# Layer 1 cross attention: negated maxima kept in one first row and copied by ScalarE, round 0's maxima taken by head, and one rest tile for rounds 1 to 3

### What does this kernel compute?

```python
ci = rms_norm(hidden_states, ln_post_cross_w)
cq = heads(ci @ cq_w, NH, CHD)                 # 16 heads x 100 queries x 8
ckv = encoder_outputs @ ckv_w
ck, cv = jnp.split(ckv, 2, axis=-1)            # 16 heads x 1444 keys x 8
...
scores = jnp.einsum('bhqd,bhkd->bhqk', q * scale, k)
p = jax.nn.softmax(scores, axis=-1)            # subtracts each row's maximum
cctx = jnp.einsum('bhqk,bhkd->bhqd', p, v)
hidden_states = hidden_states + cctx @ cdense_w
```

### What was edited?

- The negated maxima stand in row 0 alone of the query operand. The key operand's three stacked parts move down by one block of 8 rows, so that rows 0 to 7 of each head's block hold ones.
- Round 0 takes its maxima by head: four tiles of 100 columns in place of three of 128. The rest tile covers rounds 1 to 3 (a sum of three matmuls) and stands behind round 1's full tiles. Pieces: 42 in place of 39; 16 of them ahead of the first tile in place of 15.
- Each column of negated maxima is transposed to a single row (1 x 100 or 1 x 128), and a round's rest is transposed with it. ScalarE copies the row of 400 into the query operand; for rounds 1 to 3 it does so behind the four exponentials of a step. VectorE's additions are gone.
- GpSimd's scalings get a second factor of 1.0, its rest tile comes behind round 1's queries, and two load semaphores are merged.

```diff
-AHEAD1 = CHUNKS + 3
 STEP1 = 4
+AHEAD1 = NP * QUADS + STEP1
-ROWS1 = [(0, u) for u in range(FULL1)] + [(None, FULL1)] + [(r, u) for r in range(1, ROUNDS) for u in range(FULL1)]
+ROWS1 = ([(0, g) for g in range(QUADS)] + [(1, u) for u in range(FULL1)] + [(None, FULL1)]
+         + [(r, u) for r in range(2, ROUNDS) for u in range(FULL1)])
...
+REST_DONE = NP * (NEG_REST + 1)
...
         def pieces_by(t):
-            return min(PIECES1, AHEAD1 + NP * (t // STEP1) + min(NP, t % STEP1 + 1))
+            ahead = REST_DONE - AHEAD1
+            if t < ahead:
+                return AHEAD1 + t + 1
+            return min(PIECES1, REST_DONE + NP * ((t - ahead) // STEP1) + min(NP, (t - ahead) % STEP1 + 1))
...
-                    row, of = HQ * g + n * CHD1, HQ * g + r * CHD1
+                    row, of = HQ * g + (n + 1) * CHD1, HQ * g + r * CHD1
...
                 if r is None:
-                    for q in range(ROUNDS):
+                    for q in range(1, ROUNDS):
                         last = pe.matmul(ps[:, j, 0:k1 - k0], qrest[:, q, :], kst[:, q, k0:k1],
-                                         start=q == 0, stop=q == ROUNDS - 1)
+                                         start=q == 1, stop=q == ROUNDS - 1)
+                elif r == 0:
+                    last = pe.matmul(ps[0:S, j, 0:k1 - k0], qf[:, 0, u * S:(u + 1) * S], kst[:, 0, k0:k1],
+                                     start=True, stop=True)
...
-                for i in range(count):
-                    last = pe.transpose(ps[0:HQ, 7, i * P:(i + 1) * P], negs[:, first + i, :], ident[:, :])
...
+                    for g in range(QUADS):
+                        last = pe.transpose(ps[0:1, 7, g * S:(g + 1) * S], negs[0:S, g:g + 1], ident[0:S, 0:S])
+                else:
+                    for i in range(FULL1):
+                        last = pe.transpose(ps[0:1, 7, i * P:(i + 1) * P], negs[:, NEG_AT[r] + i:NEG_AT[r] + i + 1],
+                                            ident[:, :])
+                    rest = HQ * r
+                    last = pe.transpose(ps[0:1, 7, FULL1 * P:QUADS * S], negs[rest:rest + REST1, NEG_REST:NEG_REST + 1],
+                                        ident[rest:rest + REST1, rest:rest + REST1])
...
                 if c == 0:
-                    pe.wait_ge(b["q_z"], r + 4)
+                    pe.wait_ge(b["neg_r"], r + 1)
...
-            s1_piece(LAST1[0] + 1)
+            for n in range(LAST1[0] + 1, LAST1[0] + 1 + NP):
+                s1_piece(n)
             neg1(0)
-            for n in range(LAST1[0] + 2, AHEAD1 - 1):
+            for n in range(LAST1[0] + 1 + NP, AHEAD1):
                 s1_piece(n)
-            neg1_rest()
-            s1_piece(AHEAD1 - 1)
...
+            def neg1_out(r):
+                act.wait_ge(b["neg_t"], r + 1)
+                if r > 0:
+                    act.wait_ge(b["q_p"], 4 if r == 1 else 4 + r)
+                act.activation(qf[0:1, r, :], ps[0:1, 7, 0:QUADS * S], ACT.Copy).then_inc(b["neg_r"], 1)
...
+            neg1_out(0)
             for p_ in range(STEPS1 + 1):
                 if p_ < STEPS1:
                     for t in range(STEP1 * p_, STEP1 * (p_ + 1)):
                         p1_exp(t)
+                    if p_ in NEG_STEP:
+                        neg1_out(NEG_STEP[p_])
...
-                dve.tensor_tensor(qf[0:HQ, r, 0:w], ps[0:HQ, 7, 0:w], qf[0:HQ, r, 0:w].bitcast(FP32), ALU.add)\
-                   .then_inc(b["q_z"], 1)
...
-                dve.tensor_tensor(qf[0:HQ, :, FULL1 * P:QUADS * S], rest,
-                                  qf[0:HQ, :, FULL1 * P:QUADS * S].bitcast(FP32), ALU.add).then_inc(b["q_z"], 1)
```

More of the change, by code:

```diff
@@ L69 @@
 REST_SLOT = 2 * QUADS - 1
-MAX_ROW = 3 * CHD1
 FULL1 = QUADS * S // P
 REST1 = QUADS * S - FULL1 * P
-ROWS1 = [(0, u) for u in range(FULL1)] + [(None, FULL1)] + [(r, u) for r in range(1, ROUNDS) for u in range(FULL1)]
+ROWS1 = ([(0, g) for g in range(QUADS)] + [(1, u) for u in range(FULL1)] + [(None, FULL1)]
+         + [(r, u) for r in range(2, ROUNDS) for u in range(FULL1)])
 PIECES1 = NP * len(ROWS1)
-FIRST1 = [0] + [FULL1 + 1 + (r - 1) * FULL1 for r in range(1, ROUNDS)]
-LAST1 = [NP * (first + FULL1) - 1 for first in FIRST1]
+NEG_REST = QUADS + FULL1
+NEG_AT = [0, QUADS, NEG_REST + 1, NEG_REST + 1 + FULL1]
+LAST1 = [NP * QUADS - 1] + [NP * (QUADS + r * FULL1 + (r > 1)) - 1 for r in range(1, ROUNDS)]
+REST_DONE = NP * (NEG_REST + 1)
 DEN_ROW = [HQ // 2 + r if r < ROUNDS // 2 else r - ROUNDS // 2 for r in range(ROUNDS)]
@@ L205, in build_layers @@
         densel = flat[:, 8816:8816 + 2 * P].rearrange("p (r n) -> p r n", r=2)
-        negs = diag[:, :, :].rearrange("p u k -> p (u k)").rearrange("p (n c) -> p n c", c=HQ)
+        negs = diag[:, 0, 0:NEG_AT[-1] + FULL1]
         cqs = rbc[:, 0:ROUNDS * S]
@@ L238, in build_layers @@
             "x", "consts", "pos", "ctxT", "wq", "wk0", "mask", "ctx", "wv0", "wo", "w12", "qkv", "rot", "d1", "l1att", "kst0", "kst1", "kst2", "kst3",
-            "mem", "gate", "gu", "down"]}
+            "mem", "gu", "down"]}
         consts = sem("consts")
@@ L246, in build_layers @@
         DENSE = ["q0", "o0", "f1", "f2", "qk", "rt", "vt", "d1", "cq", "cd", "gu", "dn",
-                 "qm", "mc", "g2", "g3"]
+                 "qm", "mc", "gt"]
         mm = {n: sem(f"{n}_mm") for n in DENSE}
@@ L255, in build_layers @@
         A1 = {n: sem(f"a1_{n}") for n in ["q_z", "q_p", "s_mm", "smax", "nmax", "neg_t", "st_mm", "p_exp", "pv_mm",
-                                          "pv_cp", "u_ok", "den_mm", "o_ev", "made"]}
+                                          "pv_cp", "u_ok", "den_mm", "o_ev", "made", "neg_r"]}
         k_mm, k_hi, k_fin, k_one, cv_mm, cv_ok = (sem(n) for n in ("k_mm", "k_hi", "k_fin", "k_one", "cv_mm", "cv_ok"))
@@ L326, in build_layers @@
         for r in range(1, ROUNDS):
-            done = next(t for t in range(TILES1) if pieces_by(t) > LAST1[r])
+            last = REST_DONE - 1 if r == 1 else LAST1[r]
+            done = next(t for t in range(TILES1) if pieces_by(t) > last)
             NEG_STEP[done // STEP1 + 1] = r
@@ L366, in _ @@
                 ld(wmemT[:, l, :], ins["wmemT"][l], "mem")
-                ld(wgate[:, l, :, :], ins["wgate"][l], "gate")
+                ld(wgate[:, l, :, :], ins["wgate"][l], "mem")
             sp.wait_ge(A0["t_mm"], len(UNITS0) * CHUNKS)
@@ L679, in sa_transposes @@
                 last.then_inc(sa_t, 1)
-            pe.wait_ge(load["mem"], 64)
-            pe.wait_ge(load["gate"], 32)
+            pe.wait_ge(load["mem"], 96)
             pe.wait_ge(cv_ok, 2)
@@ L739, in s1_piece @@
                     pe.wait_ge(load["kst0"], 16 * 3 * QUADS)
-                elif r is None and j == 0:
+                elif r == 1 and u == 0 and j == 0:
                     pe.wait_ge(b["q_p"], 4)
@@ L743, in s1_piece @@
                         pe.wait_ge(load[f"kst{q}"], 16 * 3 * QUADS)
-                elif r is not None and r > 0 and u == 0 and j == 0:
+                elif r is None and j == 0:
+                    pe.wait_ge(b["q_p"], 5)
+                elif r is not None and r > 1 and u == 0 and j == 0:
                     pe.wait_ge(b["q_p"], 4 + r)
@@ L754, in s1_piece @@
                 last.then_inc(b["s_mm"], 1)
-            def neg1_rows(first, count):
-                for i in range(count):
-                    last = pe.transpose(ps[0:HQ, 7, i * P:(i + 1) * P], negs[:, first + i, :], ident[:, :])
-                last.then_inc(b["neg_t"], 1)
             def neg1(r):
                 pe.wait_ge(b["nmax"], 1 if r == 0 else r + 2)
+                wait(pe, b["neg_r"], r)
                 if r == 0:
                     pe.wait_ge(fold_ok, 2)
[L767 to L772, removed]
+                    for g in range(QUADS):
[7 more added lines that the diff above has]
+                                        ident[rest:rest + REST1, rest:rest + REST1])
+                last.then_inc(b["neg_t"], 1)
             def st1_tile(t):
@@ L969, in _ @@
                     pe.matmul(ps[:, 5 + 2 * m, 0:S], wgate[:, l - 2, 2, m * P:(m + 1) * P], oT, start=False, stop=True)\
-                      .then_inc(mm[f"g{l}"], 1)
+                      .then_inc(mm["gt"], 1)
                 for c in range(C):
@@ L1213, in _ @@
                 for m in range(C):
-                    act.wait_ge(mm[f"g{l}"], m + 1)
+                    act.wait_ge(mm["gt"], C * (l - 2) + m + 1)
                     act.activation(gate[:, m, :], ps[:, 5 + 2 * m, 0:S], ACT.Sigmoid, bias=vcol(f"b{l}", m))\
-                       .then_inc(ev[f"g{l}"], 1)
+                       .then_inc(ev["gt"], 1)
             table(ACT.Sqrt)
@@ L1463, in s1_max @@
                 dve.wait_ge(b["s_mm"], n + 1)
-                dve.tensor_reduce(negmin3[:, slot1(n), j:j + 1], ps[:, j, 0:k1 - k0], AX.X, ALU.max)\
+                rows = S if r == 0 else P
+                dve.tensor_reduce(negmin3[0:rows, slot1(n), j:j + 1], ps[0:rows, j, 0:k1 - k0], AX.X, ALU.max)\
```

(31 more changed lines are left out.)

### What does the profiler show before the change?

One profiled execution on the slowest core, in us unless ns is written; L12 is line 12 of the kernel. 1 busy time (PEld: TensorE's weight loads), 2 busy tenths in 40 slices (PEclk: granted clock), 3 DMA queues, 4 the chain that ended last, 5 costly groups with the idle time before them and its releaser, 6 DMA issues.

```text
span 223.4 us, 4226 instructions; the slowest of 8 cores (221.8 to 223.4 us)
## 1 busy us (share of the span) xinstructions
PE 210.0 (94%) x1623; PEld 170.2 (76%) x1623; DVE 130.5 (58%) x337; ACT 123.0 (55%) x274; POOL 32.1 (14%) x46
## 2 busy tenths in 40 slices
PE   7998989999999999999999999999999799999892
PEld 6996678879979878888997587567777557858491
DVE  0359976669759747325046919897881403255663
ACT  3363776636658856434453953066687643054943
POOL 3027800020000230076000004700000000000000
PEclk9999999999999999999999999999999999999998
DMA  4994899940000000012445552896000000000000
GB/s 95 279 240 40 302 344 333 321 160 1 0 3 0 0 0 3 0 45 35 69 68 68 65 73 29 263 299 198 3 0 3 4 0 0 4 0 0 0 3 18
DMA packets 9238, 18.82 MB, mean 84 GB/s; under 512 B 1946, under 2 KB 6530, under 8 KB 8706
## 3 DMA queue, kind: packets, MB, share of 16 engines
q1 hardware_dynamic: 9218, 18.55, 31.2%
HBM read 16.22 MB, written 0.10 MB: 73 GB/s over the span
## 4 chain that ended last, share of the span: by engine, by line
PE 74%; DVE 17%; ACT 5%; issue 2%; POOL 0%; DVEq 0%; ACTq 0%; POOLq 0%
PE ps L533 11%; PE ps L510 7%; PE ps L519 7%; PE ps L441 5%; PE ps L786 5%; DVE negmin L1464 5%; PE ps L856 4%; PE ps L800 4%; DVE wide L1332 3%; PE ps L471 3%; PE ps L873 2%; PE ps L752 2%; PE ps L937 2%; PE ps L916 2%; PE ps L616 2%
## 5 line engine op out<-in xcount | busy, mean ns | idle before, releaser
L533 PE MATMUL ps<-pt,split 128*128 128x384 f32 (+5 forms) x144 | 35.9, 363 | 0.8 <-DVE pt L1353 0.8
L1065 ACT ACTIVATE pt<-ps 128x384 fp32r<-128x384 f32 (+5 forms) x48 | 23.6, 501 | 22.3 <-PE ps L519 22.2
L1353 DVE TENSOR_TENSOR pt<-ps,pt 128x384 fp32r<-128x384 f32 (+5 forms) x48 | 27.1, 569 | 11.7 <-ACT pt L1065 11.4
L510 PE MATMUL ps<-split,qr 128*128 128x512 f32 (+3 forms) x117 | 32.3, 401 | 1.0 <-DVE split L1306 0.4
L1172 ACT ACTIVATE wide<-ps 128x400 f32<-128x400 f32 (+1 forms) x48 | 20.8, 504 | 15.3 <-PE ps L786 15.3
L1332 DVE CUSTOM_DVE_ANT_0 wide<-ps,bias 128x512 f32<-128x512 f32 (+3 forms) x39 | 24.6, 654 | 6.3 <-PE ps L510 6.2
L533 PEld LDWEIGHTS ps<-pt,split 128*128 128x128 f32 (+1 forms) x144 | 24.0, 189 | 4.6 <-DVE pt L1353 2.4
L519 PE MATMUL ps<-ident,wide 128*128 128x128 f32 (+1 forms) x156 | 25.0, 273 | 0.7 <-ACT wide L1058 0.7
L1464 DVE TENSOR_REDUCE negmin<-ps 128x1 f32<-128x512 f32 (+1 forms) x39 | 23.1, 649 | 3.8 <-PE ps L752 3.3
L519 PEld LDWEIGHTS ps<-ident,wide 128*128 128x128 f32 (+1 forms) x156 | 19.3, 137 | 5.4 <-issue 1.4
L510 PEld LDWEIGHTS ps<-split,qr 128*128 128x128 f32 (+1 forms) x117 | 19.7, 185 | 4.7 <-issue 1.5
(11 more groups left out here) (235 smaller groups left out, 333.8 us busy)
## 6 DMA issues: line engine op xcount, KB each, us to landing
early<-in_gu SPq DMA_DIRECT2D x4, 688.0 KB, 8.9
early<-in_w SPq DMA_DIRECT2D x2, 1024.0 KB, 14.2
wqkv<-in_qkv SPq DMA_DIRECT2D x2, 768.0 KB, 16.1
split<-bias SPq DMA_DIRECT2D x32, 45.1 KB
early<-in_down SPq DMA_DIRECT2D x2, 640.0 KB, 11.7
early<-in_wq SPq DMA_DIRECT2D x1, 1024.0 KB, 7.4
early<-in_wo SPq DMA_DIRECT2D x1, 1024.0 KB, 11.9
wgate<-in_wgate SPq DMA_DIRECT2D x2, 512.0 KB, 11.0
```

The costliest lines, as they stand in the source:

```text
L510: last = pe.matmul(dst, w[:, col:col + m], v[:, k0:k1], start=i == 0, stop=i == 2)
L533: last = pe.matmul(ps[:, 6, 0:w], lh[0:kr, c, :], rh[0:kr, tt % RING, 0:w], start=c == 0 and i == 0, stop=c == CHUNKS - 1 and i == 2)
L1065: act.activation(pthi[0:kr, tt % RING, 0:w], ps[0:kr, 3 + tt % RING, 0:w], ACT.Copy).then_inc(a["pt_hi"], 1)
L1353: dve.tensor_tensor(ptlo[0:kr, tt % RING, 0:w], ps[0:kr, 3 + tt % RING, 0:w], pthi[0:kr, tt % RING, 0:w].bitcast(FP32), ALU.subtract).then ...
```

### How fast was the old version?

| what | value |
|---|---|
| median of three executions | 225.14 us (225.06 to 226.42) |
| span of the profiled execution, slowest core | 223.4 us (all cores: 221.8 to 223.4) |
| granted TensorE clock, all cores | 0.990 to 0.998 |
| TensorE busy | 210.0 us, 94% |
| VectorE busy | 130.5 us, 58% |
| ScalarE busy | 123.0 us, 55% |
| GpSimd busy | 32.1 us, 14% |

### Faster or slower?

The kernel now needs 0.67% more time.

| | before | after |
|---|---|---|
| time, median | 225.43 us (four executions) | 226.98 us (four executions) |
| ratio to before | | 1.0067, 95% interval 1.0044 to 1.0091 |
| span of the profiled execution, slowest core | 223.4 us | 225.1 us |
| granted TensorE clock, all cores | 0.990 to 0.998 | 0.991 to 0.999 |

A forecast was written before the change was run, and what follows sets the result against it. VectorE's maxima were taken to bound the kernel until the first exponential tile, TensorE from there. The terms -0.85 + 1.85 - 0.3 + 0.3 - 0.2 = +0.8 us gave 225.9 us, range 224.2 to 227.2.

The forecast's parts named there:

- Ahead of tile 0: Before the first exponential tile: twelve maxima instead of nine, then about 1.5 us more; first tile 0.85 us earlier.
- The rest tile moved between the tiles: Between tiles 0 and 11: TensorE issues 17 score matmuls instead of nine, eight more at 0.23 us, 1.85 us more.
- VectorE's extra maxima run beside it: Between tiles 0 and 11: VectorE's added maxima overlap TensorE's added score matmuls; no time of their own in the sum.
- TensorE bounds the kernel from tile 0 on: From the first exponential tile on: TensorE leads the chain, with gaps before a new round; no separate size.
- The change of round: At rounds 1 and 2 the copy's wait roughly replaces the old one of some 0.5 us; round 3 adds 0.3 us.
- fewer waits and a cheaper hand-over: Two savings in the sum: 0.3 us for less waiting for maxima, 0.2 us for a cheaper hand-over at round 2.
- the 0.3 us which the forecast had put there: At round 3, where there was no wait before: ScalarE's added copy delays a step by perhaps 0.3 us.
- The strongest way to the other side: Extra score matmuls fall into TensorE's waits for maxima, all of the 0.85 us stays; about 223.9 us, no chance given.

### Why was the prediction right about the range, and too low by a microsecond?

The forecast was 225.9 us, the sum +0.8; measured were 226.98 us, and +1.5. Of the 1.1 us between the two times 0.3 is the old kernel's median, 225.14 us then and 225.43 with one more execution. The main cause of the slowdown: between tile 0 and tile 8 the changed kernel took 6.30 us where the old one took 4.20, 2.10 us more, against 1.02 us gained ahead of tile 0. Half of the 2.10 us are six rest-tile matmuls (1.10 us, which went when they were left out), the other half VectorE's two more maxima (0.99 us). The second cause is the change of round, 0.85 us more over three of them, of which 0.74 went when VectorE copied the rows of rounds 1 to 3 in place of ScalarE; and 0.29 us less at the end. Two things came in the forecast's favour by luck: 0.17 us more than forecast were gained ahead of tile 0, and for the 0.29 us it had no term.

- **Ahead of tile 0.** Forecast: twelve maxima instead of nine, then a shorter way to the tile, 0.85 us earlier. Measured: twelve maxima in 6.90 us, ScalarE's copy of the row 0.494 us in its own record (the later ones 0.477) where the forecast had put 0.43, tile 0 1.02 us earlier. The mechanism was right. One row of 400 costs ScalarE nearly as much as 128 rows of 400 (0.477 and 0.504 us). The Trainium skill, "ScalarE: Activation LUTs", section "What ACT_TABLE_LOAD costs", gives 186 ns and 0.833 ns a column for an activation of 128 partitions with immediate operands; an estimate by it for 400 columns is 519 ns, and the trace agrees within a tenth, for the single row too.
- **The rest tile moved between the tiles.** Forecast: eight more score matmuls there at 0.23 us, 1.85 us, on the engine that sets the pace, and VectorE's maxima beside it. Measured: 2.10 us, all of it before tile 8. With the rest tile cut from three matmuls a piece to one, 1.10 us of it went, so six of the eight cost 0.18 us each; with the rest tile's maxima cut to 64 columns (0.22 us instead of 0.58) nothing went, as VectorE then idled for TensorE. The direction was right, and the term was 0.25 too small because of its other part, the two more pieces. The Trainium skill, "TensorE: Matmul & The Clock Gate", section "Step-by-step: what each phase is for", has one column of the moving operand enter each cycle; an estimate by it for 512 columns at 2.4 GHz is 0.213 us, and the trace's 0.23 us in the chain agrees within a tenth.
- **"VectorE's extra maxima run beside it."** This step failed, and with it the one that TensorE bounds the kernel from tile 0 on. Between tile 0 and tile 8 VectorE had no idle time in the old kernel (4.19 us busy of 4.19); with one matmul a rest piece it was busy for 5.16 us of 5.19. So the two more pieces ahead of tile 8 cost 0.99 us (5.19 - 4.20), not 2 x 0.23. The old kernel put three pieces after four tiles, the new one a piece after each of the first eight. A tile and a piece take TensorE 0.18 + 0.23 = 0.41 us and VectorE's maximum 0.58, so TensorE waits: the chain has pieces of 0.44, 0.42 and 0.29 us there. That VectorE is the cause of this part is read from the traces; a run with six pieces in place of eight was not made.
- **The change of round.** Forecast: an old wait of some 0.5 us at rounds 1 and 2 replaced by a like one, 0.3 us more at round 3, 0.5 us taken off for fewer waits and a cheaper hand-over; -0.2 in all. This is the step that failed most. Measured: +0.24, +0.25 and +0.36 us. The old step with a change of round is 0.61 us longer than one without (3.01 against 2.40), a part of which is three transposes on TensorE (they move the step's fourth tile back by 0.25 us), which stay and get a fourth; the idle time at the wait was 0.21 us, and the new one is 0.20. So the wait was indeed replaced by a like one, and nothing came to take 0.5 us off. TensorE's part of the timeline at round 2's change, before and after (L759, L776 and L779 are the transposes, L786 and L795 the first tile of the new round, `qr` what the addition and the copy write):

```profile
159.50 0.49 PE L759 MATMUL ps<-ident,diag 128*32 128x128 f32 x3
...
161.20 0.45 PE L786 MATMUL ps<-qr,split 128*128 128x400 f32 x1 [0.21 <-DVE qr L1483]
```

```profile
160.85 0.49 PE L776 MATMUL ps<-ident,diag 128*1 128x128 f32 x3
161.27 0.17 PE L779 MATMUL ps<-ident,diag 16*1 16x16 f32 x1
...
162.80 0.45 PE L795 MATMUL ps<-qr,split 128*128 128x400 f32 x1 [0.20 <-ACT qr L1188]
```

  The wait is the same; the fourth transpose, and a gap of 0.22 us ahead of its weight load, are new. At rounds 1 and 2 they move the step's fourth tile back by 0.27 us. ScalarE's copy stands behind that tile's exponential and moves back with it, so the wait does not shrink. With the copies of rounds 1 to 3 on VectorE, and the same four transposes, the three changes took 0.22, 0.22 and 0.30 us less in the trace, within 0.06 us of the old kernel's: VectorE's copy stands behind its maxima, which the transposes do not move. At round 3 the fourth tile came 0.07 us later, and the tile after it 0.29 us more, by the wait for ScalarE's copy; that is the 0.3 us which the forecast had put there.
- **Tile 36 to the output product.** No term in the forecast; measured 0.29 us less, in the changed kernel and in all variants alike. In the old one the last four exponentials began 0.27 us later against their tile products. Why was not isolated.
- **The strongest way to the other side**, that the extra matmuls fall into time in which TensorE waits for maxima, did not happen. TensorE does wait for maxima among the first tiles, but the rest tile's matmuls come behind that, at tiles 5 to 7, where they take 2.21 us of the chain.

With round 0 in three tiles and the rest tile ahead again the kernel took 226.19 us (ratio to before 1.0030) with all copies still on ScalarE; with the copies moved to VectorE as well it was 1.0039. The two causes are therefore not a plain sum: with the pieces placed earlier the changes of round had already lost 0.63 of their 0.85 us, and a cheaper hand-over brings 0.08 us instead of 0.74. What is left against the old kernel in the trace, 0.72 us (41.34 against 40.62), is mainly the 0.83 us of the first eight tiles. The pieces pulled forward gained only 0.02 us where they had stood: in a step without pieces the fourth tile waits for the exponential of the first, since three buffers hold the tiles' scores, and the step takes 2.27 us where one with three pieces takes 2.40.

### What carries over to other kernels?

Work taken off the way to a loop's first step and put into the loop is paid at the price of the engine that sets the pace there: here 1.02 us saved ahead of it cost 2.10 us in its first eight tiles. When a loop carries side work for another engine, compare the two engines per item (0.41 against 0.58 us) before making it denser; an average over the loop hides it, and so does a row from later in the loop. When work is added ahead of a hand-over, look which queue the hand-over stands in: behind the delayed work it moves back with it, in another queue the old wait may take the delay up. Take a wait's cost from the idle time of the waiting engine in the timeline, not from the length of the step in which it stands, for that length holds work that the change keeps.

### What did the runs show of the hardware that was not expected?

A transpose of 16 values to one row took 0.17 us in its own record and came with a 0.22 us gap of the weight loads ahead of it; the tile behind it started 0.27 us later, more than a full score piece of 512 columns takes in the chain (0.23). The timings of eight cores within the stretch agreed to 0.04 us, while the times of whole executions of one kernel spread over a microsecond and more, so effects under 0.3% were read from stretches of the trace.
